# A fused attention and mixture-of-experts block: the values of half 0 ahead of half 1's transposes

### What does this kernel compute?

```python
xn = _layernorm(x, axis=-1)                                # (1, 1024, 256)
# attention: 16 heads of 16 columns, 8 standard and 8 "low", causal
fused = jnp.einsum('btc,fc->btf', x, W_attn)               # x is xn here
Qf_low = jnp.where(use_ra, wr * K_low, ws * Q_low)         # use_ra = w_rec > 0.1
Kf_low = jnp.where(use_ra, wr * Q_low, ws * K_low)         # ws, wr = sqrt(w_std), sqrt(w_rec)
Qf = jnp.concatenate([ws * Q_std, Qf_low], axis=-1)
Kf = jnp.concatenate([ws * K_std, Kf_low], axis=-1)
out = _causal_attention(Qf, Kf, V)                         # softmax(Qf Kf^T / sqrt(16)) V
attn = jnp.einsum('btc,oc->bto', out, W_proj)
# mixture: 8 experts of width 128, the top 2 per row
router_in = norm_w * (xf * jax.lax.rsqrt(var + EPS))       # xf is xn here
probs = jax.nn.softmax(router_in @ router_w.T, axis=-1)
topw, topi = jax.lax.top_k(probs, 2)
topw = topw / jnp.sum(topw, axis=-1, keepdims=True)
a = _silu(jnp.einsum('td,edf->tef', flat, gate_w)) * jnp.einsum('td,edf->tef', flat, up_w)
y = jnp.einsum('ted,te->td', jnp.einsum('tef,efd->ted', a, down_w), cw) * 4
return x + attn + y
```

### What does the change do?

The values of tiles 0 to 3 come ahead of half 1's transposes in `PREP`. VectorE now takes the low parts in an order of its own (all the transposes first), makes the low part of the values' weights, and does the scales, half 1's deviations and half 1's norm after half 0's low parts. It also scales the low columns of the second half of the q/k weights. ScalarE casts the q/k weights at value tiles 4 and 5 instead of 0 and 3, and the first expert's split comes after tile 6 instead of 5. TensorE waits for the q/k weights' low parts one column half at a time, runs 9 warming matmuls instead of 6 behind half 0's transposes, and puts the 3 behind the last transposes in another bank.

```diff
--- before.py
+++ after.py
@@ -263,7 +263,7 @@
         exp_in = [sem(f"exp_in{i}") for i in range(E // 2)]
         wproj_in, res_in = sem("wproj_in"), sem("res_in")
         consts, stack_set, vaug_set = sem("consts"), sem("stack_set"), sem("vaug_set")
-        scale_set, weff_step = sem("scale_set"), sem("weff_step")
+        scale_set, weff_step, low_scaled = sem("scale_set"), sem("weff_step"), sem("low_scaled")
         wv_set, wv_hi, wv_lo, wqk_hi, wqk_lo = (sem(n) for n in ("wv_set", "wv_hi", "wv_lo", "wqk_hi", "wqk_lo"))
         pj_hi, pj_rest, pj_lo, top_set = (sem(n) for n in ("pj_hi", "pj_rest", "pj_lo", "top_set"))
         step = sem("dve_step")
@@ -288,17 +288,19 @@
         proj_mm, out_done, out_in = sem("proj_mm"), sem("out_done"), sem("out_in")
 
 
-        PREP = [("x", c, hf) for hf in range(2) for c in range(CC)] + [("v", t) for t in range(TT)] \
+        PREP = [u for hf in range(2) for u in [("x", c, hf) for c in range(CC)] + [("v", 4 * hf + t) for t in range(4)]] \
             + [("qk", b, hf) for b in (0, 1, 2) for hf in range(2)] + [("cw", hf) for hf in range(2)] \
             + [("qk", 3, hf) for hf in range(2)]
         unit = {u: i for i, u in enumerate(PREP)}
         LAST_X, LAST_V = unit[("x", CC - 1, 1)], unit[("v", TT - 1)]
-        FIRST_SPLITS = (("v", 5), ("v", 7))
+        FIRST_SPLITS = (("v", 6), ("v", 7))
         ROUTE_AT = [unit[("qk", 0, 0)], unit[("qk", 0, 1)], unit[("qk", 1, 0)]]
 
+        LOW_ORDER = sorted((u for u in PREP if u[0] != "cw"), key=lambda u: u[0] != "x")
+
         def lows(i):
 
-            return sum(u[0] != "cw" for u in PREP[:i + 1])
+            return LOW_ORDER.index(PREP[i]) + 1
 
         block = ctx.enter_context(nc.Block())
 
@@ -426,8 +428,6 @@
             pool.wait_ge(few_in, 16)
             pool.tensor_tensor(wvr_raw[:, :, C:C + E], wvr_raw[:, :, C:C + E],
                                few[:, 2 * H:].unsqueeze(2).broadcast_to([P, CC, E]), ALU.mult).then_inc(wv_set, 1)
-            pool.wait_ge(wv_hi, 1)
-            pool.tensor_tensor(wT[1][:, :, 2 * C:], wvr_raw[:, :, :], wT[0][:, :, 2 * C:], ALU.subtract).then_inc(wv_lo, 1)
 
 
             def spread_heads(v, n):
@@ -442,13 +442,16 @@
             made = [act_t[c][:, :].rearrange("p (k h r d) -> p k h r d", k=2, h=H, r=2) for c in range(CC)]
             for c in range(CC):
                 pool.tensor_tensor(made[c][:, :, :, 0, :], std_part[c], spread_heads(k_std, 2), ALU.mult)
-                pool.tensor_tensor(made[c][:, :, :, 1, :], low_part[c], spread_heads(k_low[:, :], 2), ALU.mult)
                 pool.wait_ge(xn_done, TT)
+                if c == 0:
+                    pool.tensor_tensor(made[c][:, :, :, 1, :], low_part[c], spread_heads(k_low[:, :], 2), ALU.mult)
                 for kind in range(2):
                     ins = pool.tensor_tensor(swapped[:, c, kind], low_part[c][:, 1 - kind],
                                              k_swap[:, :].unsqueeze(2).broadcast_to([P, H, R]), ALU.mult)
                 ins.then_inc(weff_step, 1)
                 pool.wait_ge(weff_step, c + 1)
+                if c == 1:
+                    pool.wait_ge(low_scaled, 1)
                 pool.tensor_tensor(made[c][:, :, :, 1, :], made[c][:, :, :, 1, :], swapped[:, c], ALU.add).then_inc(weff_done, 1)
             for k in range(4):
                 ins = pool.memset(qst[0][:, k, :].bitcast(F32), 0.0)
@@ -552,8 +555,6 @@
             nc.scalar.activation(root[:, 0:4], veps[:, 0:4], ACT.Sqrt).then_inc(root_done, 1)
             act.wait_ge(wv_set, 1)
             nc.scalar.activation(wT[0][:, :, 2 * C:], wvr_raw[:, :, :], ACT.Copy).then_inc(wv_hi, 1)
-            act.wait_ge(var_done, 2)
-            nc.scalar.activation(root[:, 4:8], veps[:, 4:8], ACT.Sqrt).then_inc(root_done, 1)
 
             def split_expert(e):
 
@@ -571,8 +572,8 @@
                 if i == LAST_X + 1:
                     act.wait_ge(rvar_done, 1)
                     nc.scalar.activation(rroot[:, :], rveps[:, :], ACT.Sqrt).then_inc(rroot_done, 1)
-                if u in (("v", 0), ("v", 3)):
-                    c = u[1] // 3
+                if u in (("v", 4), ("v", 5)):
+                    c = u[1] - 4
                     act.wait_ge(weff_done, c + 1)
                     nc.scalar.activation(wT[0][:, c, 0:2 * C], act_t[c][:, :], ACT.Copy).then_inc(wqk_hi, 1)
                 act.wait_ge(prep_mm, i + 1)
@@ -589,6 +590,9 @@
                     for src, dst in prep_views(u, b):
                         ins = nc.scalar.activation(dst[0], src, ACT.Copy)
                     ins.then_inc(prep_hi, 1)
+                if u == ("x", CC - 1, 0):
+                    act.wait_ge(var_done, 2)
+                    nc.scalar.activation(root[:, 4:8], veps[:, 4:8], ACT.Sqrt).then_inc(root_done, 1)
                 if u in FIRST_SPLITS:
                     split_expert(FIRST_SPLITS.index(u))
                 if u in (("qk", 1, 0), ("qk", 1, 1)):
@@ -758,16 +762,14 @@
             measure(2)
             deviations(0)
             norm(range(TT // 2))
-            weigh()
             chain(measure(3))
             gather(1)
-            deviations(1)
-            norm(range(TT // 2, TT))
-
-            for i, u in enumerate(PREP):
+            dve.wait_ge(wv_hi, 1)
+            nc.vector.tensor_tensor(wT[1][:, :, 2 * C:], wvr_raw[:, :, :], wT[0][:, :, 2 * C:], ALU.subtract).then_inc(wv_lo, 1)
+
+            for u in LOW_ORDER:
+                i = unit[u]
                 b = bank[i % 8]
-                if u[0] == "cw":
-                    continue
                 if u == ("x", 0, 1):
                     router_square()
                 if u == ("v", 0):
@@ -791,6 +793,17 @@
                 for src, dst in prep_views(u, b):
                     ins = nc.vector.tensor_tensor(dst[1], src, dst[0], ALU.subtract)
                 ins.then_inc(prep_lo, 1)
+                if u == ("x", CC - 1, 0):
+                    weigh()
+                    deviations(1)
+                    norm(range(TT // 2, TT))
+                if u == ("x", CC - 1, 1):
+                    low, made = (v.rearrange("p (k h r d) -> p k h r d", k=2, h=H, r=2)[:, :, :, 1, :]
+                                 for v in (wqk_raw[:, 1, :], act_t[1][:, :]))
+                    dve.wait_ge(wqk_in, 16)
+                    dve.wait_ge(scale_set, 3)
+                    nc.vector.tensor_tensor(made, low, k_low[:, :].unsqueeze(1).unsqueeze(3).broadcast_to([P, 2, H, R]),
+                                            ALU.mult).then_inc(low_scaled, 1)
                 if i == ROUTE_AT[0]:
                     dve.wait_ge(prep_lo, lows(LAST_V))
                     route_first()
@@ -979,10 +992,10 @@
         @block.tensor
         def _(pe):
 
-            def keep_warm(n):
+            def keep_warm(n, b=bank[7]):
 
                 for _ in range(n):
-                    nc.tensor.matmul(bank[7][:, :], warm[:, 0:P], warm[:, 0:HALF], start=True, stop=True)
+                    nc.tensor.matmul(b[:, :], warm[:, 0:P], warm[:, 0:HALF], start=True, stop=True)
 
             pe.wait_ge(warm_set, 1)
             keep_warm(20)
@@ -1002,8 +1015,8 @@
                 elif u[0] == "qk":
                     _, k, hf = u
                     pe.wait_ge(prep_lo, lows(LAST_X))
-                    pe.wait_ge(wqk_lo, CC)
                     for c in range(CC):
+                        pe.wait_ge(wqk_lo, c + 1)
                         for n, (a, z) in enumerate(SPLIT3):
                             ins = nc.tensor.matmul(b[:, :], wT[a][:, c, k * P:(k + 1) * P],
                                                    xnT[z][:, c, hf * HALF:(hf + 1) * HALF],
@@ -1023,9 +1036,11 @@
                                                    start=(c == 0 and n == 0), stop=(c == CC - 1 and n == 2))
                 ins.then_inc(prep_mm, 1)
                 if u == ("x", CC - 1, 0):
-                    keep_warm(6)
+                    keep_warm(9)
                 if i == LAST_X:
-                    keep_warm(3)
+                    pe.wait_ge(prep_lo, lows(i - 7))
+                    pe.wait_ge(prep_hi, i - 6)
+                    keep_warm(3, bank[(i + 1) % 8])
 
             def row_scores(g, i):
 
```

### What does the profiler show before the change?

How to read it: one execution, slowest core, us unless ns; L and a number is a source line. 1 busy time by engine, 2 the same in 40 slices (tenths; PEclk the granted TensorE clock), 3 DMA queues, 4 the chain that set the end, 5 groups by cost and what they waited for, 6 DMA issues and landing times.

```text
span 251.8 us, 4029 instructions
## 1 busy us (share of the span) xinstructions
PE 234.6 (93%) x1359; PEld 157.1 (62%) x1359; DVE 174.9 (69%) x515; ACT 117.4 (47%) x239; POOL 122.7 (49%) x173
## 2 busy tenths in 40 slices
PE   7769999989899999999899999999999999999981
PEld 2359876778787878788755555545554453666541
DVE  2995764467777686887679998899988995116033
ACT  2147853320202213000366757567675678785830
POOL 8268972967686984844332600546005370263100
PEclk9979999999999999999999999999999999999997
DMA  6922049969750499510000002950000000001102
GB/s 202 405 85 105 3 78 231 268 134 129 129 168 1 95 146 138 124 47 0 3 1 0 0 8 27 150 82 1 7 3 0 0 3 7 0 3 49 35 3 85
DMA packets 6990, 18.59 MB, mean 74 GB/s; under 512 B 1708, under 2 KB 2220, under 8 KB 6068
## 3 DMA queue, kind: packets, MB, share of 16 engines
q1 hardware_dynamic: 6376, 17.60, 31.4%
q10 hardware_dynamic: 592, 0.71, 0.9%
HBM read 10.77 MB, written 1.08 MB: 47 GB/s over the span
## 4 chain that ended last, share of the span: by engine, by line
PE 40%; DVE 18%; POOL 16%; DMA 7%; issue 7%; ACT 5%; SPq 5%; DVEq 0%; ACTq 0%; POOLq 0%
PE banks L1128 12%; PE banks L1111 10%; PE banks L1039 6%; DMA cwb<-cw_scratch 5%; DVE banks L837 5%; POOL act_t L477 4%; DVE mx L832 4%; PE banks L1061 3%; ACT prob L637 3%; PE banks L1147 3%; SPq L329 3%; POOL gate_up_lo L460 3%; PE banks L1021 2%; DMA xs<-in_x 2%; PE banks L1073 2%
## 5 line engine op out<-in xcount | busy, mean ns | idle before, releaser
L637 ACT ACTIVATE prob<-banks 128x512 f32<-128x512 f32 (+2 forms) x160 | 76.9, 560 | 31.1 <-PE banks L1111 30.8
L1039 PE MATMUL banks<-k_stack,q_stack 128*128 128x512 f32 (+3 forms) x192 | 62.6, 358 | 3.3 <-DVE mx L837 1.9
L837 DVE CUSTOM_DVE_ANT_0 banks<-banks,mask_w 128x128 f32<-128x128 f32 (+3 forms) x128 | 59.4, 512 | 2.0 <-PE banks L1039 1.5
L499 POOL TENSOR_SCALAR_AFFINE_SELECT prob<-prob 128x256 f32<-128x256 f32 x64 | 25.3, 406 | 71.6 <-ACT prob L637 70.9
L1111 PE MATMUL banks<-q_stack,k_stack 128*128 128x512 f32 (+2 forms) x160 | 58.5, 404 | 0.0
L1111 PEld LDWEIGHTS banks<-q_stack,k_stack 128*128 128x128 f32 x160 | 28.6, 188 | 31.2 <-ACT prob L637 22.5
L832 DVE TENSOR_REDUCE mx<-banks 128x1 f32<-128x512 f32 x64 | 41.5, 682 | 5.0 <-PE banks L1039 4.9
L1039 PEld LDWEIGHTS banks<-k_stack,q_stack 128*128 128x128 f32 x192 | 34.7, 188 | 14.1 <-DVE mx L837 6.8
L1128 PE MATMUL banks<-prob,v_aug 128*32 128x512 f32 (+3 forms) x384 | 40.9, 497 | 1.5 <-ACT prob L637 1.1
L615 ACT ACTIVATE act_t<-banks 128x512 f32<-128x512 f32 x16 | 9.6, 598 | 48.6 <-PE banks L1061 48.4
L482 POOL TENSOR_TENSOR act_lo<-act_t,act_hi 128x512 fp32r<-128x512 f32 x15 | 19.3, 1287 | 21.3 <-DVE act_hi L820 21.3
(11 more groups left out here) (151 smaller groups left out, 334.6 us busy)
## 6 DMA issues: line engine op xcount, KB each, us to landing
cwb<-cw_scratch SPq DMA_DIRECT2D x16, 256.0 KB, 5.0
eraw<-in_w_exp SPq DMA_DIRECT2D x4, 768.0 KB, 7.2
q_stack<-qT_hi SPq DMA_DIRECT2D x16, 128.0 KB, 4.7
k_stack<-kT_hi SPq DMA_DIRECT2D x16, 128.0 KB, 4.8
xs<-in_x SPq DMA_DIRECT2D x1, 1024.0 KB, 4.8
q_stack<-qT_lo SPq DMA_DIRECT2D x8, 128.0 KB, 4.8
k_stack<-kT_lo SPq DMA_DIRECT2D x8, 128.0 KB, 6.5
xs<-in_x SPq DMA_DIRECT2D x3, 256.0 KB, 4.7
```

Of the source, the lines that this page charges most:

```text
L499: pool.affine_select(out=part, in_=part, compare_op=ALU.is_ge, fill=0.0, base=0, pattern=[[0, 2], [1, P]], channel_multiplier=-1).then_inc ...
L637: nc.scalar.activation(prob[n % 3][:, heads[0]:heads[-1] + 1, 0:w], STB[s % 4][:, 0:len(heads) * w].rearrange("p (h q) -> p h q", h=len(he ...
L837: ins = nc.vector.tensor_tensor_reduce(src, src, mask_w[:, HALF - w:HALF], 1.0, MASKED, ALU.add, ALU.max, mx[g % 2][:, piece, slot(hh), qt ...
L1039: ins = nc.tensor.matmul(max_bank(g, i)[:, j * wc:(j + 1) * wc], qst[g % 3][:, slot(hh), qt * P:(qt + 1) * P], kst[g % 3][:, hh // 2, k0:k ...
```

### How long did it take before?

| | |
|---|---|
| median of 3 runs | 253.57 us (253.55 to 254.08) |
| the profiled execution, its span | 253.56 us, 251.8 us |
| TensorE busy | 234.6 us (93%) |
| VectorE busy | 174.9 us (69%) |
| ScalarE busy | 117.4 us (47%) |
| GpSimd busy | 122.7 us (49%) |
| first value matmul starts | 16.89 us |
| first q matmul starts | 24.23 us |
| first gate matmul of the mixture starts | 36.60 us |

### What was expected?

TensorE hardly stops from 17 us, so only when four chains reach the mixture counts. TensorE -0.3 to +0.5 us there, plus 0 to 0.3 us waiting for k, gave +0.3 us: 253.9 us, range 252.9 to 254.9.

### What happened to the run time?

The edit hardly moved the run time (+0.35%).

The kernel after the change takes 254.78 us (median of 22 runs, 253.92 to 255.69); the kernel before, timed beside it, takes 253.75 us (22 runs). The ratio is 1.0035, with a 95% interval of 1.0021 to 1.0049: about 0.9 us slower by the ratio, and 1.03 us between the two medians.

A forecast was written before the change was run, and what follows sets the result against it.

The forecast's parts named there:

- within 0.2%: Whole kernel: the time stays within 0.2% of the kernel before; chance 0.42, against faster 0.25 and slower 0.33.
- the sum: Whole kernel: TensorE -0.3 to +0.5 us at the mixture, plus 0 to 0.3 us waiting for k: +0.3 us.
- The gain of values 0 to 3: Preparation on TensorE: values 0 to 3 start at 13.4 instead of 16.89 us and end at 16.3, at full clock.
- What was paid for it: VectorE: scales and half 1's norm move back; norm ends near 16.9 instead of 15.49 us, half 1's low parts at 19.8.
- The new bank wait: TensorE ahead of value tile 6: waits 1.1 us, until about 22.4, for tile 0's bank, freed with tile 1's logits.
- The step that failed: VectorE's routing: opened by the q cast at 25.8 to 26.1 us (25.80 before), no gain in its chain.
- The term for k: TensorE ahead of the first row scores: 0 to 0.3 us of waiting for k loads, which follow GpSimd's ones fill.
- The way to the other side: VectorE's small operations take 0.17 instead of 0.56 us, routing opens 0.8 us sooner, time 252.9 us; faster had chance 0.25.

### Why was the prediction right in its range and its side, and short in one term?

The prediction was 253.9 us, 0.3 us above before, in a range of 252.9 to 254.9 us; measured were 254.78 us, ratio 1.0035 (1.0021 to 1.0049), about 0.9 us above. It had "within 0.2%" as the likeliest outcome, and slower came. That the number fell inside the range owes something to luck: the measured time lies 0.12 us below the range's upper end, the sum had TensorE at -0.3 to +0.5 us at the mixture where it was +0.66, and the cause of the loss was not in the sum at all.

**The main cause of the measured time is a collision that the prediction left out.** VectorE's routing operations with two inputs in SBUF are held up while GpSimd runs the subtractions that make the low parts of the experts' weights. In the changed kernel the first of them took 1.26 us instead of 0.30, the transposes of the routing weights started after a wait of TensorE of 1.24 us instead of 0.17, and the mixture began 0.66 us later when both traces are counted from the first transposes. With those GpSimd operations moved behind the routing, and the first loads no longer waiting for GpSimd's fill of the k stack, the changed kernel took 253.50 us; with only the loads' wait taken out it took 254.46 us, and the loads started 0.1 us sooner. In the kernel before, moving those operations about 0.6 us later, by putting part of a fill ahead of them and changing nothing else, made it 255.07 us (median) against 253.61 us, with seven of twelve runs at 255.0 to 256.2 and five at 253.0 to 253.9.

The Trainium skill, "SBUF — State Buffer", section "Who interferes with whom", says that a VectorE instruction with two SBUF inputs contends with a GpSimd instruction that reads SBUF, not with one that only writes it. The same section of the Trainium skill says that the order of issue, and not the shape of an operation, decides which engine is blocked. The trace agrees with both: the 1.26 us operation was issued 0.12 us behind the start of a GpSimd subtraction and ended 0.08 us behind its end, while the routing's operations beside GpSimd's fills, from 29.25 us on, took 0.22 us each.

**The gain of values 0 to 3: right, and off the path.** Expected were values from 13.4 us at full clock; they started at 13.79, at 0.12 us a matmul, or at 13.3 with the input taken off, which came 0.48 us later in the trace after. But the routing opens behind ScalarE's casts of the experts' weights and of q, and q's cast moved only from 25.80 to 25.97 us, 0.3 us earlier with the input taken off.

**What was paid for it: right in the main.** Half 1's norm was to end near 16.9 us and its low parts at 19.8; they ended at 17.3 and 19.6 us, or 16.8 and 19.2 with the input taken off. The low parts were 0.6 us earlier than forecast, mostly as the small operations of the router's square between them and the norm took 1.2 us (17.21 to 18.40) and not the 1.7 of before.

**The new bank wait: right in place, and in size by terms that cancelled.** Value tile 6 takes the PSUM bank of tile 0, which VectorE frees only with tile 1's logits. TensorE was to wait 1.1 us for them, until about 22.4 us. It waited 1.24 us, until 22.73 (22.25 with the input taken off), and the last value tile ended only 0.4 us earlier than before, counted from the first transposes. On the way the scaled low part of the q/k weights took 0.85 us instead of the 0.4 of the sum, and the router's root 1.4 us (20.45 to 21.86) instead of 0.8 to 1.3; the shorter square paid for both. The bank wait is not the cause of the slowdown: with GpSimd's subtractions moved behind the routing it was still 0.74 us, tile 6 started even later (13.20 us behind the first transposes against 13.00), and the kernel was level with the one before.

**The step that failed is the routing.** The prediction had the q cast that opens it at 25.8 to 26.1 us, and it came at 25.97; but it carried the length of the chain over from before as a constant. It also had GpSimd's subtractions for the experts 0.3 to 0.8 us later, and they were 0.65 us later, input taken off. The two were not laid over each other: before, the second 1.3 us subtraction ended at 27.50 and the routing's first two-input operation started at 27.28, an overlap of 0.2 us. With the subtraction 0.65 us later and the routing 0.3 us earlier, the overlap is 1.2 us, all but the first 0.12 us of the subtraction. The chain from q's low part to the routing weights grew from 6.36 us (26.43 to 32.79) to 7.33 us (26.59 to 33.92). The term was taken as 0 and measured about +1.0 us on that chain, and about +0.7 us at the mixture once the earlier opening is taken off.

**The term for k: right in size.** A wait of 0 to 0.3 us for the k loads was in the sum. In the changed kernel the first row scores start 0.46 us behind the matmul before them (49.73 and 50.19) instead of 0.23. The prediction put it down to GpSimd's fill of the k stack, ahead of the loads, and the runs do not bear this out: with the loads' wait for that fill taken out the first load started at 34.57 instead of 34.67 us, as the loads also wait for a low part that VectorE makes behind the routing. The wait for k was gone in that trace, and the kernel still took 254.46 us.

**The way to the other side.** The prediction's case for a faster kernel was that VectorE's small operations (128x8) run at 0.17 instead of 0.56 us. It did not ask what makes them slow. In the trace of before two of them took 0.56 and 0.55 us and each ended 0.02 us behind a GpSimd operation that it overlapped, so the collision could have been seen there.

### What carries over to other kernels?

When a change moves an engine that is off the critical path, lay its new intervals over the short operations that it can hold up. Here 0.65 us of shift on GpSimd, with the routing 0.3 us earlier, turned a 0.30 us VectorE operation into 1.26 us, on the one chain that TensorE waits for. GpSimd's fills did no harm beside that chain and its subtractions did, so the fills are what to put there. And an earlier start upstream is worth only what the next join lets through: counted from the first transposes, 3.6 us at the first value matmul was 0.4 us at the first q matmul, and at the mixture a loss of 0.66 us, or, where GpSimd's subtractions ran behind the routing in both orders, a lead of 0.12 us.

Where a transfer waits for two conditions, read when each of them is met. Here the loads waited for a fill and for a low part that ended 0.1 us apart, and taking the fill out moved them by 0.1 us.

### What did the runs show of the hardware that was not expected?

The cost of one collision is set by the other engine's operation, not by one's own: 128x64 operations that take 0.23 us took 0.66, 1.20, 1.26 and 1.34 us, and the first three ended 0.08 us behind the end of the GpSimd subtraction that they met. Smaller ones fare alike. In the kernel before, VectorE and GpSimd in the router's square:

```profile
16.60 0.56 DVE L691 TENSOR_TENSOR rquot<-rstd 128x8 f32<-128x8 f32 x1
17.20 0.55 DVE L692 TENSOR_TENSOR rveps<-mv,rquot 128x8 f32<-128x8 f32 x1
...
19.80 0.17 DVE L658 TENSOR_TENSOR rroot<-rveps,rquot 128x8 f32<-128x8 f32 x1
```

```profile
16.42 0.72 POOL L452 TENSOR_TENSOR act_t<-act_t 128x256 f32<-128x256 f32 x1
17.10 0.63 POOL L444 TENSOR_TENSOR act_t<-wqk_raw,wroot 128x256 f32<-128x256 f32 x1
```

The two slow ones ended 0.02 us behind a GpSimd operation each; the third ran beside a fill.

Whether they are hit can turn on hundredths: in the kernel before with GpSimd's subtractions moved later, the first routing operation was issued at 27.56, 0.05 us ahead of a subtraction at 27.61, and took 0.23 us, and the next took 1.20. Its 12 runs spread from 252.97 to 256.23 us, where the changed kernel with the loads' wait for the fill taken out spread from 254.04 to 255.24. That the spread comes from this is likely and not shown, as only a long run has a trace.

A collision can take the clock along, in one trace: behind a TensorE wait of 1.94 us the granted clock was 0.66 over 5 us, and 512-wide matmuls started 0.43 us apart instead of 0.23, the lower of the two levels (1.2 GHz). Behind the wait of 1.24 us in the changed kernel it stayed at 1.00.
